# A four-layer attention kernel: the selector rows of K are written later, and constant filler products are placed anew

### What does this kernel compute?

```python
# layer 0 (8 heads of 32 channels), with h = group_norm(x):
qkv = einsum('bchw,oc->bohw', h, qkv_w) + qkv_b
attn = softmax(einsum('bhcn,bhdn->bhcd', q, k) * dh ** -0.5)
x = x + einsum('bchw,oc->bohw', einsum('bhcd,bhdn->bhcn', attn, v), proj_w) + proj_b
# layer 1 (one head, no norm): s = q^T k; softmax over all positions
x = einsum('oi,bihw->bohw', Wo, einsum('bcm,bnm->bcn', value, softmax(s))) * gamma + x
# layer 2, and layer 3 likewise (8 heads, group norm first):
x = x + proj(softmax(q^T k * hd ** -0.5) v)
```

### Which lines change?

In the list of steps, "setup" moves from before the first output product `("out0", 0, 0)` to behind `("projb", 1)`. GpSimd no longer waits in it for the shift `gb` but for VectorE's read of `("projb", 1)`. Of the fillers, the one ahead of "rows" is dropped, one is put ahead of `("mix", 0)`, the warm-up in the softmax of layer 0 has 10 instead of 11, and the one ahead of the moments of layers 2 and 3 has 6 instead of 2. The work on data is the same.

```diff
-WARM = {"norm": 2, "apply": 13, "softmax": 11, "stacks": 16}
-FILL = {("turn", 0): 12, ("rows",): 1}
+WARM = {"norm": 6, "apply": 13, "softmax": 10, "stacks": 16}
+FILL = {("turn", 0): 12, ("mix", 0): 1}
@@ make_plan
-             ("attv", 0), ("attv", 1), ("attb",), ("mix", 0), ("mix", 1), ("projb", 0), ("setup",),
-             ("out0", 0, 0), ("projb", 1), ("out0", 1, 0), ("add0", 0, 0), ("add0", 1, 0),
+             ("attv", 0), ("attv", 1), ("attb",), ("mix", 0), ("mix", 1), ("projb", 0),
+             ("out0", 0, 0), ("projb", 1), ("setup",), ("out0", 1, 0), ("add0", 0, 0), ("add0", 1, 0),
@@ build, GpSimd
                 elif e[0] == "setup":
-                    pool.wait_ge(affine_ready, 1)
+                    pool.wait_ge(*taken(("projb", 1)))
                     for t in range(T):
                         if t:
                             pool.wait_ge(selectors, t)
                         pool.tensor_copy(K[SPLIT:ROWS, HPT * t:HPT * (t + 1), :],
                                          const_sb[SPLIT:ROWS, SELECT:SELECT + HPT].unsqueeze(2).broadcast_to([HPT, HPT, N])
                                          ).then_inc(selectors, 1)
```

### What does the profiler show before the change?

The page is one execution under the profiler, slowest core; times in us unless marked ns, Lnnn a source line. Parts: engine busy times, 40 slices in busy tenths (PEclk is TensorE's granted clock), DMA queues, the critical chain, the costliest instruction groups (busy, mean ns, idle before and its releaser), DMA issues.

```text
span 414.3 us, 6293 instructions; the slowest of 8 cores (411.1 to 414.3 us)
## 1 busy us (share of the span) xinstructions
PE 391.8 (95%) x2469; PEld 220.5 (53%) x2469; DVE 295.1 (71%) x345; ACT 199.0 (48%) x364; POOL 176.4 (43%) x82
## 2 busy tenths in 40 slices
PE   8799989969999999999998998999999999999996
PEld 4665567724576555555334553477554554433454
DVE  4423466863488888978797774369888988797974
ACT  2210244204238446877575622326652967576750
POOL 1710013210007580996746521001954499491760
PEclk9889999999999999999999999999999999999999
DMA  5920000006990000000000000996000000000002
GB/s 125 259 88 2 0 2 0 2 0 146 232 229 4 1 2 2 0 0 2 0 2 0 2 2 0 234 227 148 2 2 0 2 0 2 0 0 2 2 27 76
DMA packets 11164, 18.90 MB, mean 46 GB/s; under 512 B 1280, under 2 KB 3456, under 8 KB 11136
## 3 DMA queue, kind: packets, MB, share of 16 engines
q1 hardware_dynamic: 10704, 18.29, 18.5%
q10 hardware_dynamic: 432, 0.21, 0.2%
HBM read 4.87 MB, written 1.05 MB: 14 GB/s over the span
## 4 chain that ended last, share of the span: by engine, by line
PE 75%; DVE 15%; POOL 4%; ACT 3%; issue 2%; DVEq 0%; ACTq 0%; POOLq 0%
PE psum L923 18%; PE psum L1083 17%; PE psum L1112 14%; PE psum L1129 10%; DVE acc_dve L552 9%; PE psum L1143 5%; POOL acc_pool L552 3%; PE psum L1126 3%; PE psum L1094 2%; PE psum L1078 2%; DVE stats L767 1%; PE psum L932 1%; ACT prob L734 1%; PE psum L959 1%; DVE side L794 1%
## 5 line engine op out<-in xcount | busy, mean ns | idle before, releaser
L879 DVE TENSOR_REDUCE negmax<-psum 128x1 f32<-128x1024 f32 x136 | 161.2, 1218 | 35.1 <-PE psum L1083 34.9
L734 ACT ACTIVATE prob<-psum 128x512 f32<-128x512 f32 x272 | 146.2, 600 | 67.6 <-PE psum L1112 57.2
L552 POOL TENSOR_TENSOR acc_pool<-prob 128x1024 f32<-128x1024 f32 (+2 forms) x16 | 40.8, 2551 | 175.1 <-ACT prob L734 112.4
L1112 PE MATMUL psum<-Q,K 100*128 100x256 f32 (+1 forms) x416 | 104.2, 344 | 6.0 <-ACT prob L734 3.9
L552 POOL TENSOR_TENSOR acc_pool<-acc_pool,prob 128x1024 f32<-128x1024 f32 (+2 forms) x34 | 103.8, 3054 | 4.9
L1112 PEld LDWEIGHTS psum<-Q,K 100*128 100x128 f32 x416 | 65.7, 188 | 63.9 <-issue 45.4
L1083 PE MATMUL psum<-K,Q 96*128 96x512 f32 x272 | 92.7, 425 | 0.0
L1129 PE MATMUL psum<-prob,vT 128*32 128x256 f32 (+1 forms) x768 | 74.8, 461 | 0.0
L1083 PEld LDWEIGHTS psum<-K,Q 96*128 96x128 f32 x272 | 45.0, 189 | 21.7 <-issue 11.1
L552 DVE TENSOR_TENSOR acc_dve<-acc_dve,prob 128x256 f32<-128x256 f32 (+2 forms) x28 | 42.2, 1507 | 3.0 <-ACT prob L734 0.3
L1129 PEld LDWEIGHTS psum<-prob,vT 128*32 128x32 f32 x768 | 16.8, 108 | 23.7 <-issue 14.4
(11 more groups left out here) (132 smaller groups left out, 299.1 us busy)
## 6 DMA issues: line engine op xcount, KB each, us to landing
K<-hi SPq DMA_DIRECT2D x12, 256.0 KB, 5.2
Q<-wqk_sb SPq DMA_DIRECT2D x12, 256.0 KB, 9.0
K<-lo SPq DMA_DIRECT2D x6, 256.0 KB, 5.7
Q<-products SPq DMA_DIRECT2D x6, 256.0 KB, 8.5
K<-products SPq DMA_DIRECT2D x6, 256.0 KB, 11.3
image<-in_x SPq DMA_DIRECT2D x4, 256.0 KB, 5.4
Q<-hi SPq DMA_DIRECT2D x4, 256.0 KB, 9.7
wqkv_sb<-in_wqkv2T SPq DMA_DIRECT2D x1, 768.0 KB, 7.2
```

The source lines that it names most:

```text
L552: engine.tensor_tensor(total, so_far, this, ALU.add).then_inc(summed[by], 1)
L734: act.activation(slot_of(layer, g, s)[:, at:at + width], bank(e)[:, 0:width], ACT.Exp, scale=1.0 if layer == 1 else SCALE).then_inc(taken( ...
L879: dve.tensor_reduce(negmax[group_number(e) % len(negmax)][:, at:at + 1], psum[:, two:two + 2, :].rearrange("p a n -> p (a n)"), AX_X, ALU. ...
L1112: ins = pe.matmul(bank(e)[:, a * w:(a + 1) * w], K[0:ROWS, h, kt * P:(kt + 1) * P], Q[0:ROWS, h, q0:q0 + w], start=True, stop=True)
```

### What were the times without the change?

| what | value |
|---|---|
| median of three runs | 421.15 us |
| the profiled execution, its time | 416.06 us |
| its span on the slowest core (core 7) | 414.3 us, mean granted clock 0.991 |
| span of core 3 / core 1 in it | 411.1 us, clock 1.000 / 411.9 us, clock 0.995 |
| busy share: TensorE, VectorE, ScalarE, GpSimd | 95%, 71%, 48%, 43% |
| chain that ended last, by engine | TensorE 75%, VectorE 15%, GpSimd 4%, ScalarE 3% |
| layer 0 in the span | 0 to about 40.6 us |

### Did it help?

The edit saved 1.1% of the run time.

The kernel after took 415.25 us (median of 5 runs, 414.94 to 415.78 us) against 421.15 us before. The ratio is 0.9891, with a 95% interval of 0.9873 to 0.9909: 0.9 to 1.3% faster, within 2%. Two more runs of the kernel before were taken beside it, 420.06 and 422.39 us, and its median stays 421.15 us. The two medians differ by 5.9 us; without the run of 2047.61 us the median of before is 420.61 us and the difference 5.4 us; the ratio stands for 4.6 us of 421.15, with its interval 3.8 to 5.3 us. Ratios here are formed from fast runs alone, those in which neither die ran longer at a lower clock. So the size of the gain is known to about a microsecond.

The account below looks back on a forecast made before the run. It took a layer 0 chain through VectorE and TensorE, with nothing beside it, as the bound. Terms of 3.1, 2.4 less 0.3, and 0.24 us were summed to 5.4 us off 421.15, giving 415.5 us, range 412.8 to 419.0.

Parts of the forecast that it names:

- The wait: Layer 0 ahead of "rows": VectorE's copy falls from 3.54 to about 0.15 us, "rows" starts near 15.4 instead of 18.50: 3.1 us gone.
- The clock: Layer 0, bias rows and keys product (1.08 and 3.78 us): no longer at half speed, 2.4 us gone, less 0.3 us.
- exposed evacuations: Layer 0, with bias rows and keys product at full clock: evacuations then exposed take back 0.3 us.
- The warm-up: Warm-up in the softmax of layer 0: one product shorter, 0.24 us.
- The fillers ahead of the moments: Ahead of the moments of layers 2 and 3: four more fillers of 0.24 us each fall in 1.60 us idle time: nothing.
- VectorE's additions from PSUM: Beside the moved selector copies: taken as not held up; if held up, up to 4 us back, about 422 us with clock drop.

### Why was the prediction right?

The prediction was 415.5 us and the time 415.25 us. That they agree to 0.25 us is partly luck: the sum of the prediction, 5.4 us off 421.15, gives 415.7 and not 415.5 us, and the gain itself is 4.6 us by the ratio of the runs (3.8 to 5.3) and 5.9 us by the medians, on either side of the 5.4 us. The main cause of the outcome: a copy of 128x2 numbers on VectorE was kept out for 3.54 us by GpSimd's wide copy from SBUF, and moving GpSimd's copies behind the second bias product of layer 0 took that wait out of a chain that runs alone. With the copies moved and nothing else the copy took 0.16 us and the kernel 417.16 us, against 420.91 us for the kernel before in the same series.

- **The wait.** The prediction read the 3.54 us as VectorE kept out by GpSimd and counted 3.1 us. The bias rows now start 0.30 instead of 3.40 us behind the transpose of the Gram block: 3.10 us. Not all of it is the copy: with GpSimd's copies moved and the fillers left as they were it was 0.62 us, so the copy is 2.78 us and the filler that was dropped ahead of the bias rows 0.32 us, which the prediction had in one term. With only the fillers placed anew the kernel took 420.75 us against 420.91, and the copy kept its 3.54 us. When the copies started early again, but behind this one copy, the kept-out operation was another one, a product of two SBUF tiles at 2.10 instead of 0.22 us. The Trainium skill, page "SBUF — State Buffer", section "Who interferes with whom", says that a copy in a two-port mode, or an operation with two SBUF inputs against a GpSimd instruction that reads SBUF, contends with GpSimd, and that the one that issues second is fully blocked. By that rule the traces agree: both kept-out operations began behind one of GpSimd's two copies (3.60 us each) and ended with it, and the operations with a PSUM input did not change. Which mode the copy ran in is not in the trace.
- **The clock.** It counted 2.1 us: 2.4 us because the bias rows and the keys product no longer run at 0.50, less 0.3 us. From bias rows to logits it was 5.10 us on the slowest core before and 2.83 us on the slowest after, 2.27 us less. Of that 2.24 us are the two groups themselves (1.08 and 3.78 us before, 0.65 and 1.97 us after, a little more than half); the 0.3 us of exposed evacuations shows in no run. The prediction read this term from the slowest core alone, and it is not the same on every core: from the transpose to the bias of layer 2 one core of before, which never lost its clock, took 23.00 us and the other seven 24.25 to 25.39 us, so the fall cost them 1.3 to 2.4 us. With the wait filled with products instead of taken away, all eight cores held 1.00 and took 23.00 or 23.01 us for that stretch, against 23.0 to 24.7 us without, on the same chip. How much of this term reaches the end of an ordinary execution was not measured by itself.
- **The warm-up.** It counted 0.24 us, and from the logits to the product behind the softmax it was 2.91 instead of 3.19 us on the slowest core, 0.28 us less; against the core that never lost its clock (3.13 us) it was 0.22 us. From the transpose to the bias of layer 2 the slowest cores differ by 5.64 us, against 5.4 forecast.
- **The fillers ahead of the moments.** This step was wrong in its reason. It booked nothing, since the four more fillers fall in 1.60 us of idle time; behind that time the first profile of before has clock 1.00. But with the selector copies moved and 2 fillers as before, the clock fell to 0.50 at just that place, on all eight cores: thirteen warm-up products took up to 4.65 instead of 2.96 us, and the projections of layer 2 started 4.57 to 4.71 us behind the moments instead of 3.49. With 2 fillers this struck 17 of 40 cores in five profiles, two of them in the second profile of the kernel before; with six it struck none of 24 in three. What that is worth in time is not shown. With the fillers placed anew and the copies left the kernel took 420.75 us against 420.91, no gain; the kernel after with 2 instead of 6 fillers took 416.08 us, a ratio to before of 0.9885 against 0.9891. The trace alone says that the six fillers keep up to 1.2 us of the gain from being given back.
- **What held by the way.** The prediction feared most that VectorE's additions from PSUM would be held up by the moved copies, about 422 us. Beside them they take 1.41 us as before.

One more thing made the profiles mislead. Profile against profile, the change brings only 0.3 us (416.06 to 415.78 us). In the profile of after, the clock of its slowest core is 0.89 over 25 us in each of the projections of layers 2 and 3, and 1.00 in that of before. The six fillers are not the cause, since the moved copies with 2 fillers have the stretches too; nor are the moved copies, since the kernel with only the fillers placed anew has them as well and takes the time of the kernel before. The 15 runs of before beside these two had mean clocks of 0.978 to 0.993 on their cores, where the one profiled execution had 0.991 to 1.000; it was the exception, 5 us below its own timed runs. No timeline of an ordinary execution of the kernel before was taken, so for it the place of the lower clock is inferred from its mean.

### What carries over to other kernels?

Look in the trace for a tiny VectorE operation that lasts as long as what GpSimd is doing beside it; if it stands in a chain, move GpSimd's work to where VectorE reads PSUM or waits, and not merely past that one operation. Count the idle time of TensorE twice, once as itself and once as the clock behind it, and after a move look again at every later gap, since a gap that was harmless can begin to cost. Set the mean clock of the profiled execution beside those of the timed runs before trusting a difference between two profiles.

### What did the runs show of the hardware?

- A gap of 1.60 us ahead of the moments of layer 2, with the same instructions around it, brought the clock to 0.50 on none of eight cores in the first profile of before, on two in its second, on three with the wait in layer 0 filled, on four of the kernel after with 2 fillers there and on all eight with the copies moved alone. In the three profiles where the cores differ, those that paid had reached the place first: the product of the moments started at 83.93 us or sooner on them and at 84.02 us or later on the others (kernel after with 2 fillers), at 86.84 and 87.25 us (before, second profile), at 86.91 and 87.28 us (wait filled). Behind 2.71 us of idle time in layer 0 one core of eight kept its full clock in the first profile of before and four in the second. The length of the gap alone doesn't decide it.
- Besides 1.2 and 2.4 GHz (0.50 and 1.00) the traces show a granted clock of 0.81: in the projections of layers 2 and 3, and on one chip for some 160 us and more, where the same kernel took 451 us. In 2 us stretches of core 2 of the kernel after:

```profile
95.00:97.00 2.00, 2.00 (x6) 0.95 (x5) 0.79 (x2) 0.69 (x1) 0.00 (x0) 1.00 1.04 208
97.00:99.00 2.00, 2.00 (x5) 0.84 (x4) 0.75 (x1) 0.69 (x1) 0.00 (x0) 0.83 1.06 218
99.00:101.00 2.00, 2.00 (x5) 0.68 (x5) 0.38 (x1) 0.69 (x1) 0.00 (x0) 0.81 1.09 229
...
111.00:113.00 2.00, 2.00 (x10) 1.71 (x9) 1.88 (x2) 0.17 (x1) 0.00 (x0) 0.88 1.07 225
113.00:115.00 2.00, 2.00 (x11) 1.69 (x10) 1.50 (x2) 0.58 (x1) 0.00 (x0) 1.00 1.07 238
```

TensorE had been busy without a gap from 89 us on when it fell, and it was as busy when the clock came back. The Trainium skill, page "TensorE: Matmul & The Clock Gate", section "Seeing it yourself", names a peak-current limiter that takes a whole die to 13/16 of the clock once three of its cores run dense matmuls. The 0.81 of these rows agrees with that figure.
